# Routing 28 of 32 tiles inside the cross-attention stage, and sorting the experts' rows in two parts of 8 and 24 tiles

### Which function is being tuned?

```python
# block 5: cross attention (2 heads of 64, 64 positions per sequence), latents = x
q, k, v = heads(ln(x) @ W_q), heads(both @ W_kv), ...     # both: ctx and x, normed
attn = softmax(mask(rmsnorm(q) * SCALE @ rmsnorm(k).T))
x = _layernorm(x + (attn @ v) @ W_out + b_out)

# block 6: experts, 14 routed (the top 2 of each row) and 2 shared
gates = jax.nn.softmax(xf @ router_w, axis=-1)
top_v, top_i = jax.lax.top_k(gates, 2)
masked = zeros.at[rows, top_i].set(top_v); masked /= masked.sum(-1) + EPS
def _ffn(xn, rw, W1, W2):
    h = xn * rsqrt(mean(xn * xn) + RMS_EPS) * rw
    return silu(h @ W1) @ W2
routed = vmap(_ffn)(rms_w, w1, w2)                         # D 128, hidden 256
x = _layernorm(x + einsum('end,ne->nd', routed, masked) + shared)
```

### What was edited?

- The cross stage's loops are unrolled. In turns 3, 5, ..., 15 TensorE turns four finished tiles of X into `p_pt`, ScalarE copies them to `raw_t`, TensorE multiplies them by the router weights in the next turn, into `p_pt` again, and ScalarE copies the logits to `raw_logits`. That is 28 of the 32 tiles; the last 4 are routed in the expert stage.
- In a turn TensorE does the transposes of queries and keys ahead of the head projections, ScalarE spreads ahead of squaring, and VectorE copies the probabilities ahead of the head norms.
- The expert stage sorts tiles 0 to 7 and 8 to 31 as two parts with places of their own: 29 + 61 = 90 slot tiles instead of 77. The second part's counts, gates and places come after two of the eight groups of the shared experts. Slots of the first part wait only for its own 16 scatters.
- ScalarE sums the squares itself (`accum_out`), tile by tile, and writes both copies of a normalised row at once.

```diff
-SLOT_TILES = (2 * BATCH * SEQ + ROUTED * (P - 1)) // P
+HALVES = ((0, 8), (8, 32))
+HALF_SLOTS = tuple((2 * (b - a) * P + ROUTED * (P - 1)) // P for a, b in HALVES)
+SLOT_TILES = sum(HALF_SLOTS)
...
+    raw_turned, raw_ready, routed, logits_ready = sig("raw_turned"), sig("raw_ready"), sig("routed"), sig("logits_ready")
+    raw_t = sb("raw_t", [P, 4, P])
+    p_route = p_pt[:, 0, 0:4 * ROUTED].rearrange("p (t e) -> p t e", e=ROUTED)
...
+    def all_turns(turn):
+        for k in range(TURNS):
+            turn(k, k % 2, k < TURNS - 1, k < TURNS - 2, k < TURNS - 3, k < TURNS - 4)
+
+    def to_turn(k):
+
+        return (k - 3) // 2 if k >= 3 and k % 2 else None
+
+    def to_route(k):
+        return to_turn(k - 1)
...
+        def turn_raw(g):
+            pe.wait_ge(tail.done.sem, tail.done.now(2 * g + 1, 1))
+            for j in range(4):
+                last = pe.transpose(p_pt[:, j, :], X[:, 4 * g + j, :], W["ident"])
+            last.then_inc(raw_turned.sem, 1)
+
+        def route(g):
+            pe.wait_ge(raw_ready.sem, raw_ready.now(g, 1))
+            for j in range(4):
+                last = pe.matmul(p_route[:, j, :], raw_t[:, j, :], W["router"], start=True, stop=True)
+            last.then_inc(routed.sem, 1)
...
+            if to_turn(t - 1) is not None:
+                pe.wait_ge(raw_ready.sem, raw_ready.now(to_turn(t - 1), 1))
+            if to_route(t - 1) is not None:
+                pe.wait_ge(logits_ready.sem, logits_ready.now(to_route(t - 1), 1))
...
         def turn(t, par, one, two, three, four):
+            if one:
+                qk_transposes(t + 1, t + 2 if two else t + 1)
             if two:
                 project_heads(t + 2, par)
-            if one:
-                qk_transposes(t + 1, t + 2 if two else t + 1)
             weigh(t)
             if one:
                 scores(t + 1)
             mix(t, par)
             if three:
                 transposes(t + 3, queries=t + 1)
+            if to_turn(t) is not None:
+                turn_raw(to_turn(t))
+            if to_route(t) is not None:
+                route(to_route(t))
             project(t)
             if two:
                 project_values(t + 2, par)
 
+        def all_turns_here():
+            all_turns(turn)
+            route(to_route(TURNS))
...
+        def copy_raw(g):
+            act.wait_ge(raw_turned.sem, raw_turned.now(g, 1))
+            act.wait_ge(routed.sem, routed.before(g, 1))
+            nc.scalar.activation(raw_t[:, :, :], p_pt[:, :, :], ACT.Copy).then_inc(raw_ready.sem, 1)
+
+        def copy_logits(g):
+            act.wait_ge(routed.sem, routed.now(g, 1))
+            nc.scalar.activation(raw_logits[:, 4 * g:4 * g + 4, :], p_route, ACT.Copy).then_inc(logits_ready.sem, 1)
+
         def turn(t, par, one, two, three, four):
+            if one:
+                spread(t + 1)
             if two:
                 square(t + 2)
-            if one:
-                spread(t + 1)
             if one:
                 place_values(t + 1, 1 - par)
             copy_mixed(t)
@@ -1874,9 +1910,17 @@
                 to_features(t + 3, 1 - par)
             if one:
                 exp(t + 1)
+            if to_turn(t) is not None:
+                copy_raw(to_turn(t))
+            if to_route(t) is not None:
+                copy_logits(to_route(t))
+
+        def all_turns_here():
+            all_turns(turn)
+            copy_logits(to_route(TURNS))
...
-        def turn(t, par, one, two, three, four, behind=True):
+        def turn(t, par, one, two, three, four):
+            copy_probs(t)
             if two:
                 head_norms(t + 2)
-            copy_probs(t)
-            if behind:
+            if t:
...
-            sp.wait_ge(scattered, 16 * 2 * TILES)
             for k in range(SLOT_TILES):
+                for h in range(2):
+                    if k == STARTS[h]:
+                        sp.wait_ge(scattered[h], 16 * 2 * (HALVES[h][1] - HALVES[h][0]))
...
                 nc.gpsimd.tensor_tensor(rnorm[:, s], mean_sq[:, s], W["minus_half"][:, 0:8], ALU.pow).then_inc(rooted, 1)
-            for g in range(GROUPS):
-                pool.wait_ge(normed, GT * (g + 1))
-                s = slice(g * GT, g * GT + GT)
-                nc.gpsimd.tensor_copy(rows[:, s, 1, 0:D], rows[:, s, 0, 0:D]).then_inc(doubled, 1)
             pool.wait_ge(landed["places"], 32)
             pool.wait_ge(listed, 1)
-            pool.wait_ge(gates_ready, 1)
-            pool.wait_ge(doubled, GROUPS)
-            for c in range(2):
-                pool.wait_ge(placed_done, c + 1)
-                for j in range(TILES):
-                    nc.gpsimd.indirect_dma_start(
-                        out=sorted_rows, out_offset=bass.IndirectOffsetOnAxis(ap=place[:, c, j:j + 1], axis=0),
-                        in_=rows[:, j, c, :], in_offset=None, bounds_check=SLOT_TILES * P - 1, oob_is_err=False)\
-                        .then_inc(scattered, 16)
+            for h, (m, n) in enumerate(HALVES):
+                pool.wait_ge(normed, n)
+                pool.wait_ge(gates_ready, h + 1)
+                for c in range(2):
+                    pool.wait_ge(placed_done, 2 * h + c + 1)
+                    for j in range(m, n):
+                        nc.gpsimd.indirect_dma_start(
+                            out=sorted_rows, out_offset=bass.IndirectOffsetOnAxis(ap=place[:, c, j:j + 1], axis=0),
+                            in_=rows[:, j, c, :], in_offset=None, bounds_check=SLOT_TILES * P - 1, oob_is_err=False)\
+                            .then_inc(scattered[h], 16)
...
+            def count(h):
+                a, z = HALVES[h]
+                pe.wait_ge(ready, 5)
+                pe.wait_ge(masked, h + 1)
+                m = mask[:, a:z, :].rearrange("p t e -> p (t e)")
+                pe.matmul(p_before[:, 0:(z - a) * ROUTED], W["before"], m, start=True, stop=True)
+                pe.matmul(p_total[:, 0:(z - a) * ROUTED], ones[:, :], m, start=True, stop=True).then_inc(counted, 1)
...
-            turn_raw(0)
-            for g in range(GROUPS):
-                if g + 1 < GROUPS:
-                    turn_raw(g + 1)
-                route(g)
+            turn_raw()
+            route()
             turn_normed(0)
             turn_normed(1)
-            count()
+            count(0)
             pe.wait_ge(shared_scaled, 1)
             shared_up(0)
             for g in range(GROUPS):
@@ -2630,6 +2667,8 @@
                 if g + 2 < GROUPS:
                     turn_normed(g + 2)
                 shared_down(g)
+                if g == 1:
+                    count(1)
...
-            def square(g):
-                if g >= 2:
-                    act.wait_ge(summed_sq, g - 1)
-                nc.scalar.activation(squares[:, g % 2, :, :], group(g), ACT.Square).then_inc(squared, 1)
+            def raw_copy():
+                act.wait_ge(raw_turned, 1)
+                nc.scalar.activation(raw_t[:, :], p_x[0][:, :], ACT.Copy).then_inc(raw_ready, 1)
+
+            def square(j):
+                k = j % (2 * GT)
+                if j >= 2 * GT:
+                    act.wait_ge(squared, j - k)
+                nc.scalar.activation(squares[:, k, :], X[:, j, :], ACT.Square, accum_out=ssq[:, j:j + 1]).then_inc(squared, 1)
 
             def normalise(j):
                 act.wait_ge(rooted, j // 8 + 1)
-                nc.scalar.activation(rows[:, j, 0, 0:D], X[:, j, :], ACT.Copy, scale=rnorm[:, j:j + 1]).then_inc(normed, 1)
+                nc.scalar.activation(rows[:, j, :, 0:D], X[:, j, :].unsqueeze(1).broadcast_to((P, 2, D)), ACT.Copy,
+                                     scale=rnorm[:, j:j + 1]).then_inc(normed, 1)
...
+            def exponentials(h):
+                s = slice(*HALVES[h])
+                act.wait_ge(shifted, h + 1)
+                nc.scalar.activation(exps[:, s, :], logits[:, s, :], ACT.Exp).then_inc(exped, 1)
+                act.wait_ge(picked, h + 1)
+                nc.scalar.activation(low_gate[:, s, :], low_logit[:, s, :], ACT.Exp).then_inc(exped, 1)
+
+            for j in range(2 * GT):
+                square(j)
+            raw_copy()
+            for j in range(2 * GT, 4 * GT):
+                square(j)
             for j in range(2 * GT):
                 normalise(j)
             normed_copy(0)
             normed_copy(1)
-            for j in range(2 * GT, 4 * GT):
-                normalise(j)
-            act.wait_ge(picked, 1)
-            nc.scalar.activation(low_gate[:, :, :], low_logit[:, :, :], ACT.Exp).then_inc(exped, 1)
+            exponentials(0)
             for j in range(4 * GT, TILES):
+                square(j)
+            for j in range(2 * GT, TILES):
                 normalise(j)
             shared_silu(0)
             for g in range(GROUPS):
@@ -2716,6 +2761,8 @@
                     shared_silu(g + 1)
                 if g + 2 < GROUPS:
                     normed_copy(g + 2)
+                if g == 1:
```

(99 more changed lines are left out.)

151 lines of the change are left out of this document (28 added, 123 removed).

### What did one profiled run look like?

One profiled execution on the slowest core, in us unless ns is written; L12 is line 12 of the kernel. 1 busy time (PEld: TensorE's weight loads), 2 busy tenths in 40 slices (PEclk: granted clock), 3 DMA queues, 4 the chain that ended last, 5 costly groups with the idle time before them and its releaser, 6 DMA issues. The chain is left out here.

```text
span 1359.4 us, 30742 instructions
## 1 busy us (share of the span) xinstructions
PE 1151.1 (85%) x10047; PEld 821.6 (60%) x10047; DVE 863.6 (64%) x2238; ACT 835.3 (61%) x1849; POOL 578.3 (43%) x799
## 2 busy tenths in 40 slices
PE   2788799997999999999998999977887678909874
PEld 1465567775555555555655677756776565709861
DVE  3688588887566666666664778776879645117742
ACT  2675567665777777777775666646677645306633
POOL 2334344444222222222221444525556435766773
PEclk9799999999999999999999999988889958959997
DMA  9940000000000000000000000000000000114335
GB/s 309 113 21 1 8 18 12 12 12 2 1 0 0 0 0 0 0 0 0 0 0 0 7 0 0 0 9 9 16 12 15 1 1 28 53 58 105 104 81 190
DMA packets 55546, 40.65 MB, mean 30 GB/s; under 512 B 14433, under 2 KB 50017, under 8 KB 55345
## 3 DMA queue, kind: packets, MB, share of 16 engines
q1 hardware_dynamic: 50096, 27.42, 10.6%
q0 software_dynamic: 4512, 9.32, 2.1%
q10 hardware_dynamic: 864, 3.02, 0.6%
HBM read 23.21 MB, written 16.53 MB: 29 GB/s over the span
## 5 line engine op out<-in xcount | busy, mean ns | idle before, releaser
L1250 ACT ACTIVATE sm_hidden<-sm_p_h 128x1024 f32<-128x1024 f32 x128 | 124.2, 1023 | 105.4 <-PE sm_p_h L1343 103.5
L1353 PE MATMUL sm_p_g<-sm_hidden,sm_combine_t 128*64 128x512 f32 x512 | 124.1, 605 | 1.3 <-ACT sm_hidden L1250 1.3
L952 DVE TENSOR_REDUCE at_neg_max<-at_p_s 128x16 f32<-128x1024 f32 x64 | 78.4, 1224 | 49.0 <-PE at_p_s L796 48.8
L725 POOL TENSOR_TENSOR at_centred<-at_tail_total,at_tail_moments 128x256 f32<-128x256 f32 x32 | 19.7, 615 | 169.7 <-DVE at_tail_moments L111 169.7
L2516 POOL DMA_INDIRECT results<-ex_y_out,ex_x_in x77 | 75.5, 980 | 32.7 <-issue 17.7
L1156 POOL TENSOR_TENSOR sm_rnorm<-sm_floor_ssq,minus_half 128x1 f32<-128x1 f32 x32 | 17.6, 551 | 156.5 <-DVE sm_floor_ssq L1430 156.5
L912 ACT ACTIVATE at_probs_t<-at_p_pt 128x512 f32<-128x512 f32 x128 | 69.5, 594 | 23.2 <-PE at_p_pt L807 22.5
L958 DVE TENSOR_TENSOR at_shifted<-at_p_s,at_neg_max 128x1024 f32<-128x1024 f32 x64 | 78.1, 1221 | 3.7
L796 PE MATMUL at_p_s<-at_spread_k,at_spread_q 64*128 64x256 f32 x512 | 73.2, 405 | 1.1 <-POOL at_spread_k L708 1.1
L2508 POOL DMA_INDIRECT sorted_rows<-ex_rows,ex_place x64 | 62.4, 975 | 25.6 <-issue 19.2
L807 PE MATMUL at_p_pt<-pack,at_probs 128*128 128x128 f32 x512 | 70.8, 282 | 2.8 <-ACT at_probs L905 1.5
(11 more groups left out here) (338 smaller groups left out, 3395.0 us busy)
## 6 DMA issues: line engine op xcount, KB each, us to landing
ex_x_in<-sorted_rows SPq DMA_DIRECT2D x77, 65.0 KB, 1.9
sorted_rows<-zeros SPq DMA_DIRECT2D x1, 4966.5 KB, 45.0
ew<-w SPq DMA_DIRECT2D x1, 2048.0 KB, 13.3
at_c_in<-ctx SPq DMA_DIRECT2D x16, 128.0 KB
cr_c_in<-ctx SPq DMA_DIRECT2D x16, 128.0 KB, 2.1
ex_rows<-results SPq DMA_DIRECT2D x4, 512.0 KB, 8.2
ex_rows<-results ACTq DMA_DIRECT2D x4, 512.0 KB, 8.5
out<-X SPq DMA_DIRECT2D x8, 256.0 KB, 2.3
```

Source lines behind the costliest of these rows:

```text
L952: nc.vector.tensor_reduce(neg_max[:, p, :], p_s[p][:, :, :, :, :].rearrange("p h b j k -> p (h b j) k"), AX_X, ALU.max, negate=True).then_ ...
L1250: nc.scalar.activation(hidden[:, c, :, :].rearrange("p b h -> p (b h)"), p_h[c % 2][:, :, :].rearrange("p b h -> p (b h)"), ACT.Gelu).then ...
L1353: last = pe.matmul(p_g[rows(b), :], combine_t[:, par, c, rows(b)], hidden[:, c, b, :], start=(c == 0), stop=(c == C - 1))
```

### How long did it take before?

| | before |
|---|---|
| median of 3 runs | 1359.48 us (1356.11 to 1361.45) |
| profiled execution, own time | 1361.27 us |
| its span | 1359.4 us |
| busy: PE, DVE, ACT, POOL | 85%, 64%, 61%, 43% |
| mean granted clock of TensorE | 0.938 |
| first and last start of the copy of the mixed values in the cross stage (ACT L1853, x32) | 943.9 and 1089.0 us |
| first matmul of the expert stage | 1095.4 us |
| scatters to `sorted_rows` (L2508) | 64, 62.4 us busy, 25.6 us idle ahead of them |
| scatters to `results` (L2516) | 77, 75.5 us busy, 32.7 us idle ahead of them |
| chain that ended last: largest part | POOL sorted_rows L2508, 4% of the span |

### What happened to the run time?

Slower: a run takes 0.56% more time than it did.

The changed kernel took 1365.37 us (median of 7 runs, 1364.06 to 1370.69), the kernel before 1358.47 us in the same runs: a ratio of 1.0056, 95% interval 1.0040 to 1.0072. The profiled execution's span went from 1359.4 to 1365.1 us.

The account below looks back on a forecast made before the run. The prediction took GpSimd's queue of indirect DMAs, 1.27 us each, to bound the end, with VectorE nearly full in the cross stage. Its sum was 1359.5 + 10.5 (expert stage) + 1 (cross stage) = 1371 us, between 1358 and 1384.

Parts of the forecast that it names:

- start of the second part plus 176 us: Expert stage, GpSimd's queue: the end comes 138 x 1.27 = 176 us after the second part's 48 row scatters start.
- The expert stage's term, +10.5 us: Expert stage: second part's scatters start at 1161 us, chain ends at 1337, 10.5 us later than before; closing sums follow.
- The cross stage's term, +1 us: Cross stage: squares waiting for spread keys, unrolling giving most back, routing squeezed into TensorE and ScalarE: +1 us over the stage.
- the price of a turn: Cross stage, VectorE nearly full at 8.5 us a turn: its sums of squares wait for spread keys, 0.6 us a turn.
- The strongest way to the other side: Cross stage: new order shortens the turn by 1.2 us, 17 us in all, giving 1353 us; faster had chance 0.14.
- What leaves the front of the expert stage is spent on padding: Expert stage: about 20 us of routing leaves its front, spent on padding and on the later second part.
- more if TensorE's clock is still low: Expert stage: two shared groups end near 1151 us, later by an unstated amount if TensorE's clock is still low.

### Why the prediction of the time was right, and where its sum was not

The forecast was 1371 us (1358 to 1384), slower with a chance of 0.72; the kernel measured 1365.4 us against 1358.5, slower by 0.56%. The direction and the account of the expert stage held. What was said of the cross stage did not, and its term came near only because two large effects, neither of which its sum had at its size, mostly cancel.

**Main cause.** GpSimd issues the scatters of rows and then of results one after the other at 1.28 us each, and this queue sets the end. Sorting in two parts pads each apart, 90 slot tiles instead of 77: 13 x 1.28 = 16.6 us more. Shown directly: the changed kernel with the sorting in one part took 1345.0 us, and the same with 13 empty slot tiles added 1361.4 us. The remaining 4 us are the split in time, whose break of 15.4 us takes the place of one of 8.8 us. With all of it the kernel took 1365.4 us. That it is GpSimd's queue and not TensorE's work on the tiles is shown by moving the second part's count one shared group earlier: TensorE came to its first slot tile at the same point of the stage (102.0 us after its start), yet the last scatter came 7.2 us earlier and the time fell to 1359.8 us.

**The rule "start of the second part plus 176 us": right.** It was worked out as 138 indirect DMAs at 1.27 us (which is 175.3 us; in the same way 141 of them are 179.1 and not 179.8 us, slips that change nothing). In the changed kernel the second part starts at 1154.44 us and the last scatter ends at 1331.5: 177 us. Moving the second count one shared group earlier moved second part and end together by 7 us; computing VectorE's last two mean squares earlier, on which GpSimd's last two roots wait, did the same.

**The expert stage's term, +10.5 us: right in size.** The forecast kept the stage's start and put the second part at 1161 us, 65.6 us into the stage. Measured, it came 64.0 us into it, and the end of the chain stood 9.9 us later in the stage than before (240.0 against 230.1). The reason given also held: the four roots stand ahead of the first scatter in GpSimd's order, and the last two wait for VectorE's second routing. The first scatter was put at 1126 us, 30.6 us into the stage, and came after 28.2 us. Starting with only 8 tiles therefore brought 0.8 us (in one part it came after 29.0 us). With the two mean squares put ahead of that routing it came after 21.6 us, and the kernel took 1358.4 us.

**The cross stage's term, +1 us: wrong in sign.** In the profiled executions the expert stage starts 4.9 us earlier, 3.8 us of it from a shorter cross stage. By the medians, +6.9 us in all less 9.9 us in the expert stage leaves some -3 us, an estimate. The failed step is the price of a turn. The new order was charged with 0.6 us a turn, of which unrolling was to give back most, against a turn of 8.5 us read within a loop body. That reading left out the turn across the loop's end: at full clock the kernel before took 8.33 and 9.60 us in turn, 8.97 on average, unrolled in the old order 8.92, and with the new order 8.93. So the order costs nothing at full clock. And most of the stage was not at full clock: the kernel before ran at a mean clock of 0.83 there, with turns of 9.6 to 11.1 us, and these the new order removes. Unrolling and new order without any routing took 1346.4 us, where unrolling alone took 1358.0: 12 us from the order.

**The strongest way to the other side, "the order shortens the turn by 1.2 us, 17 us in all": most of the gain was there, but not for that reason.** At a given clock the order does not shorten the turn (8.93 against 8.92 us); it takes the slow turns away. The mean turn fell from 9.68 to 8.87 us with unrolling and order. What ate much of the gain was the routing in the same stage: with four transposes and four matmuls for TensorE and two copies for ScalarE, every two turns, the stage took 5 to 10 us longer than with the order alone, and up to four slow turns were back. That the forecast of +1 us was only some 4 us off is thus luck: a gain of 12 us and this loss stand behind it, and the sum had neither at its size.

**"What leaves the front of the expert stage is spent on padding": half right.** Routing 28 tiles elsewhere, with ScalarE's sums of squares and its double write, brought the first scatter from 41.3 to 29.0 us into the stage, 12.3 us; no run separates the three. But the stage also starts later (1089.8 against 1078.7 us in the two profiled executions), so that the three together came to 1 us in the time (1346.4 to 1345.0), too little to tell from nothing with 4 runs of each. The gain was thus spent in the cross stage already, and the padding came on top. The ladder of medians: unrolled 1358.0, new order 1346.4, routing moved 1345.0, 13 slot tiles 1361.4, two parts in time 1365.4.

**What the traces say of the pages.** The Trainium skill, "DMA: Bandwidth & Descriptors", section "SWDGE vs HWDGE vs iDMA", says that a program on a GpSimd core computes the descriptors of DMAs issued there. The trace agrees: 0.97 us of GpSimd's time for each tile of 128 rows, whether it is full or empty padding. The same page's section "Anatomy of one DMA — SWDGE (gpsimd) path" puts the fixed cost of one at about 2.0 us, mostly the wait for the receipt. From issue to landing the trace has a median of 2.3 us, which agrees, but back to back each cost only the 1.28 us from one issue to the next, and that is the number to multiply.

The lower clock after idle time was left without a price in the prediction ("more if TensorE's clock is still low"), and it cost little: TensorE stood still from 1105 to 1125 us, the granted clock of the next 10 us was 0.76 (between 1.2 and 2.4 GHz), then 1.00, and VectorE added the second shared group from 54.2 us into the stage, where the prediction had 55.6. The Trainium skill, "TensorE: Matmul & The Clock Gate", Part 1, says that the throttled state is the default and activity releases it; these stretches agree.

**Left open.** Why the clock of the kernel before fell to 0.83 in the cross stage while TensorE was 8.3 us of 10 busy, and why the new order keeps it at 1.00, no run here settles. The profiled executions place 8.3 of the order's 12 us between the first and the last copy of the stage, nearly all of it in the slow turns; where the rest lies is open. What the loop's ends cost is open too: unrolling alone gave 0.9991 (0.9971 to 1.0012).

### To carry to other kernels

Count what the one engine that never idles has to issue, and price a change by it. A split that pads each part apart pays for the padding on that engine, and must win more than that by its earlier start. Before splitting a stage for an earlier start, follow what stands ahead of the first product in each engine's own order: here two roots, needed only for later tiles, waited for work behind a later routing and held both parts back by 7 us. When an order of work is judged by one turn, take a whole period of the loop (a turn within the body and the one across its end), and compare turns at the same clock: here the two orders were equal at full clock, and the difference lay in how many turns ran at the lower one.

### What was not expected of the hardware?

- Two orders of the same instructions, both unrolled, differed by 12 us in the time. At full clock their turns are equally long (8.92 and 8.93 us); one order had turns of 10.2 to 10.5 us at a mean granted clock of 0.83 to 0.84 in between, the other none, with its clock at 1.00 from 930 to 1060 us.
- An indirect DMA of 128 padding rows occupied GpSimd as long as one of real rows (0.97 us): 13 empty tiles cost 16.4 us in the time, 1.26 us each.
- ScalarE wrote 256 elements from 128, with a scale, in a pace of 0.41 us (16 in 6.49 us) against 0.30 us for 128 before (16 in 4.77 us), which made GpSimd's copies of the rows unnecessary.
